# Reordering a Fourier-filtered convolution: two channels per upsampling matmul, two groups at once on row halves, stages of neighbouring images interleaved

**Trace summary.** The page is one execution under the profiler, slowest core; times in us unless marked ns, Lnnn a source line. Parts: engine busy times, 40 slices in busy tenths (PEclk is TensorE's granted clock), DMA queues, the critical chain, the costliest instruction groups (busy, mean ns, idle before and its releaser), DMA issues. The chain is left out here.

```text
span 10640.5 us, 160176 instructions
## 1 busy us (share of the span) xinstructions
PE 8176.2 (77%) x40070; PEld 4263.6 (40%) x40070; DVE 7697.5 (72%) x10627; ACT 5993.9 (56%) x9862; POOL 6145.0 (58%) x5637
## 2 busy tenths in 40 slices
PE   7999999999865677777777777777777777777666
PEld 5777777777643222222222222222222222222244
DVE  4555454544497688888888888888888888888798
ACT  3434343434365566666666666666666666666465
POOL 0000000000286577777777777777777777777787
PEclk9999998999876888888888888888888888888776
DMA  2110111010122334344343443434434344343322
GB/s 42 26 32 16 36 24 36 12 36 12 40 93 85 104 118 127 115 127 124 118 127 115 127 123 118 127 114 128 123 119 127 114 128 123 119 127 113 107 93 89
DMA packets 759902, 980.07 MB, mean 92 GB/s; under 512 B 295721, under 2 KB 394794, under 8 KB 759434
## 3 DMA queue, kind: packets, MB, share of 16 engines
q1 hardware_dynamic: 759434, 975.39, 31.8%
HBM read 664.61 MB, written 109.05 MB: 73 GB/s over the span
## 5 line engine op out<-in xcount | busy, mean ns | idle before, releaser
L1165 DVE TENSOR_TENSOR_SCAN mamba_state<-mamba_ps,mamba_carry,mamba_inflow 128x512 f32<-128x512 f32 x3072 | 3733.0, 1265 | 180.8 <-ACT mamba_ps L1302 179.8
L1444 POOL TENSOR_TENSOR mamba_state<-mamba_state,mamba_c_all 128x1536 f32<-128x1536 f32 x1024 | 3523.9, 3441 | 188.3 <-POOL mamba_carry L1439 188.3
L1302 ACT ACTIVATE mamba_ps<-mamba_spread,mamba_a_neg 128x512 f32 (+1 forms) x3072 | 1972.7, 682 | 896.8 <-DVE mamba_state L1165 886.8
L1533 PE MATMUL mamba_ps<-mamba_state,mamba_fold 128*64 128x512 f32 x6144 | 1676.2, 688 | 38.6 <-POOL mamba_state L1444 38.6
L1149 DVE TENSOR_TENSOR mamba_inflow<-mamba_spread,mamba_ps 128x1024 f32<-128x1024 f32 x1024 | 1249.5, 1220 | 621.1 <-ACT mamba_ps L1291 538.0
L406 POOL COPY conv_staged<-conv_wide 64x480 f32 x320 | 200.1, 628 | 2579.2 <-PE conv_ps L423 1492.2
L1423 POOL TENSOR_TENSOR mamba_inflow<-mamba_spread,mamba_b_all 128x512 f32<-128x512 f32 x1024 | 1301.1, 1271 | 2.3 <-DMA mamba_spread<-mamba_raw 2.3
L261 DVE TENSOR_TENSOR conv_poly<-conv_ps,conv_slope 128x500 f32<-128x500 f32 x960 | 650.2, 678 | 623.5 <-ACT conv_slope L344 620.9
L1489 PE MATMUL mamba_ps<-mamba_u_t,mamba_w_taps 96*64 96x512 f32 x2304 | 887.0, 736 | 115.2 <-ACT mamba_raw L1247 112.8
L439 PEld LDWEIGHTS conv_ps<-conv_w_t,conv_poly 128*100 128x100 f32 x9600 | 898.3, 168 | 148.4 <-issue 148.4
L1533 PEld LDWEIGHTS mamba_ps<-mamba_state,mamba_fold 128*64 128x64 f32 x6144 | 461.9, 158 | 1166.1 <-issue 1121.7
(11 more groups left out here) (127 smaller groups left out, 11260.8 us busy)
## 6 DMA issues: line engine op xcount, KB each, us to landing
mamba_b_all<-bc_rows SPq DMA_DIRECT2D x2048, 128.0 KB, 2.8
mamba_c_all<-bc_rows SPq DMA_DIRECT2D x2048, 128.0 KB, 2.8
mamba_spread<-mamba_raw SPq DMA_DIRECT2D x768, 256.0 KB, 4.0
mlp_tok<-x SPq DMA_DIRECT2D x256, 192.0 KB, 2.4
conv_raw<-in_x SPq DMA_DIRECT2D x16, 1536.0 KB, 14.8
conv_image<-in_x SPq DMA_DIRECT2D x32, 768.0 KB, 9.2
x<-conv_image SPq DMA_DIRECT2D x32, 768.0 KB, 7.4
x<-mlp_tok SPq DMA_DIRECT2D x128, 192.0 KB, 1.9
```

Of the source, the lines that this page charges most:

```text
L1165: v.tensor_tensor_scan(state[:, i % STATES, j, :], ps[:, DECAY_BANK + j, :], inflow[:, i % 2, j, :], start, ALU.mult, ALU.add).then_inc(st ...
L1302: ins = s_.activation(ps[:, DECAY_BANK + j, :], spread_of(n, i % 2, 0)[:, j, :], ACT.Exp, scale=a_neg[:, j, i // 2:i // 2 + 1])
L1444: g_.tensor_tensor(state[:, i % STATES, :, :], state[:, i % STATES, :, :], c_all[:, i % C_SLOTS, :].unsqueeze(1).to_broadcast([128, JB, T] ...
L1533: ins = t.matmul(ps[64 * b:64 * b + 64, j, :], fold[:], state[:, (pair * 2 + b) % STATES, j, :], start=False, stop=pair == N // 2 - 1)
```

**Timings so far.**

| what | value |
|---|---|
| time, median of 3 | 10640.83 us (10615.43 to 10658.99) |
| the profiled execution, its time and its span | 10642.3 us, 10640.5 us |
| TensorE busy over the whole span | 8176.2 us (77%) |
| 70 to 420 us, inside the convolution: TensorE busy | 333.73 us of 350 |
| same stretch: VectorE, ScalarE, GpSimd busy | 173.57, 145.93, 25.28 us |
| same stretch: granted TensorE clock | 0.98 of full speed |
| eviction `wide` <- PSUM, 128x400, mean on VectorE and ScalarE | 842 ns, 840 ns |

**Task.**

```python
x = x + _L0_conv_ref(_ln_c(x), L0_conv_W1, L0_conv_b1, L0_conv_W2, L0_conv_b2, L0_conv_coef)

xu = _upsample_rfft(xc)                 # 64x64 -> 128x128, by zero-padding the spectrum
h = jnp.transpose(xu, (0, 2, 3, 1))
h = h @ W1.T + b1                       # 96 -> 384
h = coef[:, 0] + coef[:, 1] * h + coef[:, 2] * (h * h)
h = h @ W2.T + b2                       # 384 -> 96
hc = jnp.transpose(h, (0, 3, 1, 2))
hl = _lpf_rfft(hc, cutoff=0.5)          # low-pass
out = hl[:, :, ::2, ::2]                # back to 64x64
```

**Modification.** Upsampling takes two channels as one stationary operand of 128 columns, so a matmul gives both channels of one image, and each image gets a bank of its own (four banks instead of two). `wide` then has even and odd channels on the two partition halves, with both images side by side. GpSimd copies a pair of groups in four pieces, one group to each half of the partitions of `staged`, which has one buffer now, and the grid products of the two groups alternate between the row halves of TensorE. The order of stages on TensorE is new: the first group of the next image is taken up to `hidden` before and between the down and out stages of the image before, and the next pair's upsampling comes ahead of the last down stage. The layer norm of the next pair is spread over nine steps. The weights' rows are loaded in the new order of channels.

```diff
-        wide = sb("wide", [128, GRID, C])
-        staged = sb("staged", [128, 2, GC, C])
+        wide = sb("wide", [128, 2, GRID, C2])
+        staged = sb("staged", [128, GC, C])
...
 # GpSimd
-                        for odd in range(2):
-                            pool.wait_ge(filled[odd], nth(p, odd, image_use(odd, i, q)))
-                            nc.gpsimd.tensor_copy(staged[on, odd, :, :],
-                                                  wide[on, bass.ds(q * (2 * GC) + odd * GC, GC), :]
-                                                  ).then_inc(staged_ready, 1)
+                        pool.wait_ge(filled[1], fine_use(p, 1, i, q))
+                        for odd in range(2):
+                            lines = bass.ds(q * (2 * GC) + odd * GC, GC)
+                            for k in range(2):
+                                nc.gpsimd.tensor_copy(staged[64 * odd:64 * odd + 64, :, C2 * k:C2 * k + C2],
+                                                      wide[64 * k:64 * k + 64, i, lines, :]).then_inc(staged_ready, 1)
...
 # TensorE
-            def to_grid(p, i, q, odd):
-                on = slice(64 * i, 64 * i + 64)
...
-                for g in range(GC):
-                    ins = t.matmul(ps[0:C, odd, g * GRID:(g + 1) * GRID], staged[on, odd, g, :], up_t[on, :],
-                                   start=True, stop=True)
-                ins.then_inc(filled[odd], 1)
+            def to_grid(p, i, q):
...
+                for g in range(GC):
+                    for odd in range(2):
+                        on = slice(64 * odd, 64 * odd + 64)
+                        ins = t.matmul(ps[0:C, odd, g * GRID:(g + 1) * GRID], staged[on, g, :], up_t[on, :],
+                                       start=True, stop=True)
+                        if g == GC - 1:
+                            ins.then_inc(filled[odd], 1)
...
+            def up(p):
...
+                for s in range(UP_STEPS):
+                    for i in range(2):
+                        k = s % 2 * 2 + i
+                        pe.wait_ge(emptied[k], up_use(p, k, s) + 1)
+                        settle(pe)
+                    for g in range(STEP_C):
+                        at = (s * STEP_C + g) * 2
+                        for i in range(2):
+                            on = slice(64 * i, 64 * i + 64)
+                            ins = t.matmul(ps[:, s % 2 * 2 + i, g * GRID:(g + 1) * GRID],
+                                           normed[on, at:at + 2, :].rearrange("w c h -> w (c h)"), up_t[on, :],
+                                           start=True, stop=True)
+                            if g == STEP_C - 1:
+                                ins.then_inc(filled[s % 2 * 2 + i], 1)
...
+            def groups_of(p, i):
...
+                with pe.Fori(0, LAST_Q) as q:
+                    to_grid(p, i, q + 1)
+                    mix(p, i, q, 0)
+                    hidden(p, i, q + 1, 0)
+                    mix(p, i, q, 1)
+                    hidden(p, i, q + 1, 1)
+                mix(p, i, LAST_Q, 0)
+                mix(p, i, LAST_Q, 1)
...
+            def body(p, last):
+                groups_of(p, 0)
+                to_grid(p, 1, 0)
+                hidden(p, 1, 0, 0)
+                down(p, 0)
+                hidden(p, 1, 0, 1)
+                to_out(p, 0, last)
+                groups_of(p, 1)
+                if not last:
+                    up(p + 1)
+                down(p, 1)
+                if not last:
+                    to_grid(p + 1, 0, 0)
+                    hidden(p + 1, 0, 0, 0)
+                to_out(p, 1, last)
+                if not last:
+                    hidden(p + 1, 0, 0, 1)
...
 # VectorE
             def step(p, i, q):
+                polys_of(p, i, q - 1, 1)
                 to_fine(p, i, q)
-                polys_of(p, i, q - 1, 1)
                 to_mixed(p, i, q - 1)
                 polys_of(p, i, q, 0)
...
+            def body(p, last):
+                with dve.Fori(1, STEPS) as q:
+                    step(p, 0, q)
+                polys_of(p, 0, LAST_Q, 1)
+                to_mixed(p, 0, LAST_Q)
+                to_fine(p, 1, 0)
+                polys_of(p, 1, 0, 0, True)
+                to_narrow(p, 0)
+                for s in range(OUT_STEPS):
+                    to_image(p, 0, s, last)
...
+                    for q in range(1, STEPS):
+                        step_with_norm(p, 1, q)
+                polys_of(p, 1, LAST_Q, 1)
+                to_mixed(p, 1, LAST_Q)
+                if not last:
+                    to_wide(p + 1)
+                to_narrow(p, 1)
+                if not last:
+                    to_fine(p + 1, 0, 0)
+                for s in range(OUT_STEPS):
+                    to_image(p, 1, s, last)
+                    if not last and s < HB:
+                        poly_of(p + 1, 0, 0, 0, s)
```

More of the change, by code:

```diff
@@ L60, in conv_layer @@
     STEP_C = 4
-    UP_STEPS = C // STEP_C
+    C2 = C // 2
+    UP_STEPS = C2 // STEP_C
     GC = 5
@@ L64, in conv_layer @@
     GN = GC * GRID
+    STEPS = GROUPS // 2
+    LAST_Q = STEPS - 1
     DN_C = 8
@@ L68, in conv_layer @@
     ROWS = SIDE // PIECES
-    LAST_Q = GROUPS // 2 - 1
-    START = GROUPS // 2 - 2 * PIECES
     HALF_H = SIDE // 2
     OUT_STEPS = HALF_H * C // BANK
+    UP_USES = UP_STEPS // 2
+    DN_USES = DN_STEPS // 2
+    OUT_USES = OUT_STEPS // 2
     EPS = 1e-6
[L75 to L80, removed]
     with ExitStack() as ctx:
@@ L133, in conv_layer, with outs_before, up_use, fine_use @@
         settled = sem("settled")
-        N_LOADS = 8
+        N_LOADS = 9
         def settle(eng):
             eng.sem_inc(settled, 1)
[L141 to L159, removed]
+        def outs_before(p, i, q):
+            if q is None or (isinstance(q, int) and q == 0 and i == 0):
+                return 0 if isinstance(p, int) and p == 0 else 2 * p - 1
+            return 2 * p + (0 if isinstance(q, int) and q == 0 else i)
+        def up_use(p, k, s):
+            before = p * UP_USES + s // 2
+            if k >= 2:
+                return p * 2 * GROUPS + before
+            return p * 2 * STEPS + before + (outs_before(p, 0, None) * OUT_USES if k == 0 else 0)
+        def fine_use(p, k, i, q):
+            return (p * 2 + i) * STEPS + q + (p + 1) * UP_USES + (outs_before(p, i, q) * OUT_USES if k == 0 else 0)
+        def hidden_count(p, i, q, odd):
+            return (p * 2 + i) * GROUPS + q * 2 + odd
+        def hidden_use(p, j, i, q, odd):
+            return hidden_count(p, i, q, odd) + ((p + 1) * UP_USES if j < 2 else 0)
+        def mix_use(p, i, q):
+            return (p * 2 + i) * (STEPS + DN_USES) + q
+        def dn_use(p, i, s):
+            return 5 + s % 2, mix_use(p, i, STEPS + s // 2)
+        def out_use(p, i, s, last):
+            if s % 2:
+                return 7, (p * 2 + i) * OUT_USES + s // 2
+            ahead = 1 if i == 0 or not last else 0
+            ups = p + 1 + (i if not last else 0)
+            return 0, (p * 2 + i + 1) * STEPS + ahead + ups * UP_USES + (p * 2 + i) * OUT_USES + s // 2
         block = ctx.enter_context(nc.Block())
@@ L167, in _ @@
             sp.dma_start(down_t[:], consts["down_t"]).then_inc(weights_loaded, 16)
-            sp.dma_start(w1_t[0:C, :], w["w1_t"]).then_inc(weights_loaded, 16)
+            for k in range(2):
+                sp.dma_start(w1_t[C2 * k:C2 * k + C2, :], w["w1_t"].rearrange("(c k) o -> k c o", k=2)[k]
+                             ).then_inc(weights_loaded, 16)
             sp.dma_start(w1_t[C:C + 1, :], w["b1"].unsqueeze(0)).then_inc(weights_loaded, 16)
@@ L200, in body @@
                         sp.dma_start(image[64 * half:64 * half + 64, :, :], rows).then_inc(image_loaded, 16)
[L201 to L204, removed]
+                    for step in (OUT_STEPS - 2, OUT_STEPS - 1):
+                        k, use = out_use(p, i, step, last)
+                        sp.wait_ge(emptied[k], use + 2)
+                        settle(sp)
                     for half, rows in enumerate(halves(x_out, b)):
@@ L226, in rows_of, with mean @@
                 return slice(t * ROWS, (t + 1) * ROWS)
-            def centre(p, t):
+            def mean(p, t):
                 rows = rows_of(t)
@@ L233, in centre @@
                 own.done(v.tensor_scalar(means[:, rows], sums[:, rows], 1.0 / C, None, ALU.mult))
+            def centre(p, t):
+                rows = rows_of(t)
                 v.tensor_tensor(raw[:, rows, :], raw[:, rows, :],
@@ L249, in scale, with to_wide @@
                                 ALU.mult).then_inc(normed_ready, 1)
+            def to_wide(p):
+                for s in range(UP_STEPS):
+                    k = s % 2 * 2
+                    dve.wait_ge(filled[k], up_use(p, k, s) + 1)
+                    v.tensor_copy(wide[:, 0, :, s * STEP_C:(s + 1) * STEP_C].rearrange("h w c -> h c w"),
+                                  ps[:, k, 0:STEP_C * GRID].rearrange("h (c w) -> h c w", c=STEP_C)
```

(176 more changed lines are left out.)

66 lines of the change are left out of this document (7 added, 59 removed).

**Forecast.** TensorE's work and short waits were taken to bound the convolution; savings of about 150 us (grid), 95 (upsampling) and 65 (waits) summed to about 310 us, 10,330 us. The prediction was 10,340 us, range 10,270 to 10,500.

**Outcome.** The kernel now needs 3.8% less time.

The changed kernel took 10,244.9 us (median of 4, 10,243.36 to 10,261.65), the kernel before in the same comparison 10,649.91 us: ratio 0.9623, 95% interval 0.9607 to 0.964. All of it lies in the convolution: the first matmul of the MLP behind it started at 2,867.68 us before and at 2,468.84 us after, 398.8 us earlier, and the two profiled spans differ by 399.3 us.

The account below looks back on a forecast made before the run.

Parts of the forecast that it names:

- grid products of two groups overlapping on the two row halves of TensorE: Convolution's grid products: a pair of groups falls from 2.06 to about 1.1 us, 160 times, saving about 150 us.
- an upsampling with half the matmuls: Convolution's upsampling: a stage falls from 23 to about 11 us in each of 8 pairs, saving about 95 us.
- waits at stage seams: TensorE's waits before stages in the convolution, about 95 us: interleaving puts other matmuls there, saving 65 us.
- the rate of the old upsampling: Basis for the grid overlap: 32 matmuls on alternating row halves in 1.59 us, 50 ns each, with the same 100 columns.
- twelve evictions: New upsampling stage: held by twelve evictions of 0.84 us on each engine, about 11 us.
- The doubt that the 128-column weight loads would queue behind one another: Grid and upsampling: grid pair about 1.7 us, upsampling about 20 us, gain 55 + 20 + 65 us, time about 10,500.
- The new waits that were feared: TensorE in the convolution: new short waits for VectorE's copies appear, so 65 us of about 95 us is counted on.
- The slower outcome named in the prediction: Grid and upsampling: each matmul pays load and product, costing 195 and 100 us against 65 regained, 10,870 us; slower 0.04.

**Why the time fell by more than forecast.**

The forecast was 10,340 us, from 10,270 to 10,500, as the sum of three gains: about 150 us from grid products of two groups overlapping on the two row halves of TensorE, 95 from an upsampling with half the matmuls, 65 from waits at stage seams. Measured: 10,244.9 us against 10,649.91 us.

**The main cause.** In the convolution TensorE sets the pace. Added up over its six kinds of matmul there, it was busy 2,754.4 us before and 2,428.4 us after, 326 us less, and its waits fell by 68 us; together 394 of the 399 us by which the two profiled runs differ. The 326 us are two things. With spare matmuls put into the waits of the old kernel, which kept its clock up, the same six kinds took 2,663.5 us: 91 us were clock. The other 235 us are matmul time saved at full clock: grid products from 347.0 to 177.3 us, upsampling from 163.8 to 101.0 us, the other four kinds 3 us together. So of the gain about 170 us is the overlap and merging in the grid, about 63 us the upsampling, 68 us waits, 91 us the clock. Against the forecast's 150, 95, 65 and nothing, the clock is the miss. That the first three together came out near their forecast of 310 us is partly luck: the grid gave 20 us more and the upsampling some 30 us less than reckoned.

**The step that failed: a wait was priced at its own length.** The forecast took the old order's waits, of 0.3 to 4.8 us, as the time that they last, and no term of it was the clock. But behind some of these waits the granted clock fell from 1.00 to 0.50, that is from 2.4 to 1.2 GHz, and stayed there while TensorE was fully at work: behind one of 0.78 us it was 0.52 on average for 34 us with TensorE busy 32.61 of them, and the down stage took 30.04 instead of 17.1 us. In the old kernel such dips cost 95.6 us of full-speed time from 100 to 2,840 us (counted with the waits inside them), in the changed one none to 2,440 us and 1.7 us in its last stage. The granted clock of 0.98 in one stretch of 350 us stood among the figures before, and no term used it; yet two or three per cent of 2,750 us, 55 to 83 us, is as much as the whole waits term, and a later stretch of 350 us, from 1,470 us, was at 0.93. The Trainium skill, page "TensorE: Matmul & The Clock Gate", section "What's actually happening", says that the clock has two states, half and full, and is set by how busy TensorE was of late. The trace agrees on the two levels: the records of the granted clock have 0.50 and 1.00 and nothing else in any run here.

**That the waits do it was shown both ways.** Adding 87.2 us of useless matmuls to the old kernel at its waits made it 95 us faster (ratio 0.991, 0.9894 to 0.9927), the clock lost in the convolution (length times 1 minus granted clock) falling from 95.6 to 0.0 us. Putting only the old stage order back into the changed kernel, with its new matmul shapes, cost 194 us: 85 of them in waits, and 112 in the same matmuls taking longer, with 141.4 us of clock lost. Useless matmuls in those waits took the clock lost to 10.4 us and the time down by 77 us. So neither the old matmul shapes nor chance held the clock back.

One rival was not run: useless matmuls at places without a wait, which would tell filled waits from added work. The traces speak against it. All 26 falls of the clock in the old kernel, from 100 us to the end of the convolution, came within 5 us of the start of a wait of 0.78 us or more, and so did all 27 with the old order put back. In the changed kernel 15 of the 16 down stages began without a wait, and none of these lost the clock.

**Grid products: right in mechanism, a little undersized.** From the rate of the old upsampling, 50 ns an instruction on alternating halves, the forecast took an overlap of the two groups: 150 us. Twenty instructions took 1.03 us from start to start where two times ten had taken 2.06, about 165 us, and 170 by busy time at full clock. With the halves one behind the other twenty took 1.63 us and the kernel was 87 us slower, so somewhat over half comes from the alternation itself. For the rest there are rows, but no run of its own: twenty in one block on one row half took 1.87 us in the old kernel, so about 0.19 us goes with one block instead of two and 0.24 us with the second row half. The Trainium skill, page "TensorEngine Tiling (Array Packing)", section "Gotcha 1: PSUM Pressure", says that row tiles have to write to different PSUM banks. The changed code does that. The old upsampling did not: its two row halves wrote to one bank, on different partitions of it, and alternated at 50 ns an instruction all the same; the same bank and the same partitions for both halves was not tried.

**Upsampling: oversized.** The forecast let twelve evictions (copies out of PSUM) of 0.84 us on each of VectorE and ScalarE bound the new stage, 11 us. They took 0.88 us, but did not bound it. Its matmuls took 1.02 us for sixteen, and a wait of 0.39 us for the eviction came with every second round: 14.1 us a stage, and 63 us of matmul time saved, some 66 with the waits for evictions, instead of 95. The doubt that the 128-column weight loads would queue behind one another, at 107 ns each, was also too dark: with one half's matmuls issued behind the other's they came every 84 ns, alternating every 63 ns. That order cost 27 us in all.

**Waits: right in their own length.** 65 us were counted on and 67.9 us went. The new waits that were feared are there, 17.7 us for VectorE's copy of the grid products. The slower outcome named in the prediction, that alternating halves hide no load, is excluded by blocks of twenty grid instructions in 1.10 us, where ten took as long before.

**What to carry to other kernels.**

Where TensorE sets the pace, read the granted clock stage by stage and beside each wait before pricing a change that closes gaps: behind a wait of about a microsecond a dip cost 1.7 to 6.8 us of full-speed time here, and 17 us in the two worst of 26. Interleaving independent stages gained both the waits and the clock here; if the order can't be changed, spare matmuls in the gaps can win the clock's part for a few lines of code, and are a cheap test of whether it is there. Small matmuls with 64 rows of contraction, like the grid products here, are worth pairing on the two row halves in alternation, in one block.

**What the runs showed of the hardware.**

- A short wait does not always lower the clock, and what it costs varies widely. Of the 16 waits of 0.78 us before a down stage, two in the old kernel and four with the old order put back were followed by a dip. These six dips lasted 34.1 us each, through nearly the whole down stage with TensorE at work, which then took 30 us; without a dip the stage took 17.14 us. All other dips behind 100 us lasted 3.4 to 13.7 us. The changed kernel still has waits of up to 1.5 us, 43.3 us in all, and its clock did not fall below 1.00 from 100 to 2,440 us. What tells the two kinds of wait apart stays open.
- Two blocks of ten grid instructions with other work between them took 2.06 us, one block of twenty on one row half 1.87 us, one block of twenty with one change of row half 1.63 us, one block of twenty in alternation 1.03 us.
- Weight loads of 128 columns on 64 rows have a mean duration of 192 ns, and followed one another every 84 ns on one half and every 63 ns in alternation.
